# A gated cross-attention and FFN kernel: the weights' grid on VectorE alone, the gates as one row, and new orders

## The diff under test

Each weight piece is now rounded on VectorE by two instructions, max and then subtract, the second reading the first one's result; GpSimd has no part in it. The two gates come as one row of two numbers, on ScalarE's DMA queue, and TensorE spreads them over the 128 partitions by a product with ones after 15 zero products. The variance's epsilon is added by a tensor-tensor add in place of a tensor-scalar one. The row bound of a tile ("P") is a step of its own. The weighing of a tile can begin and end with any group, and the six orders are drawn anew: the first fills are those of context group 1, the weights' loads and rounding stand later, and the first two projections stand among the last hidden steps.

```diff
-    WARM = 22
+    WARM = 15
     SP_ORDER = steps("""
-        x0 c0:0 x1 c0:2 c0:3 c0:1 m0 m1 x2 c1:0 g x3 c1:2 c1:1 w0 c1:3 b2 w1 c2:0 m3 c2:1 w2 m2 b3 c2:3 w3 c2:2
-        c3:1 w4 c3:3 c3:0 w5 c3:2 o3 o1 o2 o4 o5 o0 o6 o7""")
+        x0 c0:1 c0:2 c0:0 c0:3 x1 m0 x2 c1:1 c1:2 m1 c1:3 x3 m2 c1:0 b2 w0 c2:1 c2:0 w1 b3 c2:3 c2:2 w2 m3
+        c3:0 c3:1 c3:3 w3 c3:2 w4 w5 o3 o1 o0 o4 o5 o2 o6 o7""")
...
     DVE_ORDER = steps("""
-        G0 X0 G1 C0:1 C0:0 C0:6 C0:4 C0:5 C0:3 X1 C0:2 G2 M0:0 M0:1 G3 C1:0 C1:1 X2 M1:0 T0:1 T0:0 C1:3 G4 C1:2
-        W0 C1:4 C1:5 M1:1 O0 T0:2 M2:0 T0:3 C1:6 D2:0 D2:1 M2:1 W1 T1:0 T1:1 D2:2 A0 T1:3 O1 X3 M3:0 U0 T1:2
-        M3:1 W2 T2:0 A1 T2:2 M4:0 T2:1 O3 D3:0 T3:1 D3:1 T2:3 O2 T3:3 C2:6 A2 T3:0 M4:1 M5:0 T3:2 X4 U1 O4 D3:2
-        T4:0 A3 U2 U3 T4:3 T4:2 M5:1 T4:1 W3 M6:0 T5:2 C3:6 T5:0 M6:1 A4 U4 M7:0 T5:1 O5 T5:3 M7:1 T6:0 A5 W4
-        T6:1 U5 O6 T6:2 T6:3 O7 H0 T7:0 A6 U6 T7:3 T7:2 T7:1 H1 W5 A7 U7 H2 H3 H4 H5 H6 H7 H8 H9 H10 H11 H12 H13
-        H14 Y0 H15 Y1 Y2 Y3 Y4 Y5 Y6 Y7""")
+        G0 C0:3 C0:2 X0 C0:5 C0:4 G1 C0:6 C0:0 C0:1 G2 M0:1 X1 M0:0 P0 C1:2 C1:3 M1:1 C1:4 T0:3 C1:5 O0 T0:1
+        T0:0 X2 G3 C1:6 M1:0 P1 C1:1 C1:0 M2:1 T0:2 M2:0 D2:1 A0 P2 T1:2 T1:1 G4 D2:0 D2:2 O1 T1:3 X3 O2
+        M3:0 T1:0 T2:3 T2:1 M3:1 P3 A1 W0 T2:0 M4:0 T2:2 X4 U1 U0 D3:0 T3:1 C2:6 D3:1 T3:0 A2 M4:1 T3:3 T3:2
+        P4 M5:0 W1 M5:1 T4:2 D3:2 P5 O3 A3 O4 T4:1 T4:3 W2 T4:0 M6:0 U2 C3:6 U3 W3 A4 T5:0 M6:1 T5:2 T5:3 P6
+        O5 W4 O6 T5:1 M7:1 M7:0 P7 U4 T6:0 A5 T6:3 U5 T6:2 W5 T6:1 H0 O7 T7:0 A6 T7:1 H1 H2 T7:2 U6 T7:3 A7
+        U7 H3 H4 H5 H6 H7 H8 H9 H10 H11 Y0 H12 H13 H14 Y1 H15 Y2 Y3 Y4 Y5 Y6 Y7""")
     POOL_ORDER = steps("""
-        F0 Z0:0 Z0:2 Z0:1 Z0:3 F1 Z1:1 Z1:0 F2 F3 I0 D2:0 I1 D2:2 D2:1 Q0 Z2:1 Z1:3 Z1:2 I2 D3:0 Z2:0 D3:1 Q1 Q2
-        Z2:3 Z2:2 D3:2 Q3 F4 I3 Z3:1 Q4 Z3:0 Z3:3 Z3:2 Q5 I4 Q6 Q7 I5""")
+        Z0:1 Z0:2 F0 Z0:0 Z0:3 F2 F1 Z1:0 Z1:1 D2:1 D2:0 F3 Z1:2 Z1:3 D2:2 Z2:0 Q1 Z2:1 Q0 F4 D3:1 D3:0 Z2:3
+        Z2:2 D3:2 Q3 Q2 Z3:0 Z3:3 Z3:2 Z3:1 Q5 Q4 Q6 Q7""")
     PE_ORDER = steps("""
-        X0 C0:1 C0:0 C0:4 C0:6 C0:5 S0:0 X1 C0:3 C0:2 S0:3 S0:2 S0:1 C1:1 C1:0 X2 S1:0 S1:1 S1:3 T0:1 T0:0 C1:3
...
-        H0 T6:2 V6:0 V6:1 T7:0 V6:2 V6:3 T7:1 T7:3 H1 T7:2 V7:0 V7:1 V7:2 V7:3 N2 H2 H3 H4 H5 N3 H6 H7 H8 H9 H10
-        H11 H12 H13 H14 H15 Y0 Y1 Y2 Y3 Y4 Y5 Y6 Y7""")
+        C0:3 C0:2 C0:5 X0 C0:4 S0:1 C0:0 C0:1 C0:6 S0:2 S0:3 S0:0 X1 C1:2 C1:3 S1:2 C1:4 S1:3 S1:0 C1:5 T0:3
...
+        T6:3 V5:1 H0 T6:2 H1 T6:1 V6:0 T7:0 V6:2 T7:1 V6:1 V6:3 H2 T7:2 V7:0 V7:1 T7:3 N2 V7:2 V7:3 H3 H4 H5
+        H6 N3 H7 H8 H9 H10 H11 Y0 H12 H13 H14 H15 Y1 Y2 Y3 Y4 Y5 Y6 Y7""")
...
-            def round_w(i):
-
-                pool.wait_ge(wg_ready, dve_w[("W", i)])
-                link(nc.gpsimd.tensor_tensor(ws[:, i % 2, :], ws[:, i % 2, :], wg[:, :], ALU.add))
-                nc.gpsimd.tensor_tensor(wq[:, i, :], ws[:, i % 2, :], wg[:, :], ALU.subtract).then_inc(w_ready, 1)
...
-                actor.wait_ge(g_in, 32)
-                nc.scalar.activation(tg[:], graw[:], ACT.Tanh).then_inc(tg_ready, 1)
+                actor.wait_ge(g_spread, 1)
+                nc.scalar.activation(tg[:], pv[:, 0:2], ACT.Tanh).then_inc(tg_ready, 1)
...
-                nc.vector.tensor_scalar(eps_[:, tiles[0]:tiles[-1] + 1], mv_[:, tiles[0]:tiles[-1] + 1, 1], EPS, None,
-                                        ALU.add).then_inc(var, 1)
+                nc.vector.tensor_tensor(eps_[:, tiles[0]:tiles[-1] + 1], mv_[:, tiles[0]:tiles[-1] + 1, 1],
+                                        eps[:, 0:len(tiles)], ALU.add).then_inc(var, 1)
...
-                nc.vector.tensor_scalar(wg[:, :], wg[:, :], GRID_MIN * 2.0 ** 20, None, ALU.max).then_inc(wg_ready, 1)
+                w = ws[:, i % 2, :]
+                nc.vector.scalar_tensor_tensor(out=w, in0=wg[:, :], scalar=GRID_MIN * 2.0 ** 20, in1=w,
+                                               op0=ALU.max, op1=ALU.subtract).then_inc(w_far, 1)
+                dve.wait_ge(w_far, dve_w[("W", i)])
+                nc.vector.scalar_tensor_tensor(out=wq[:, i, :], in0=wg[:, :], scalar=GRID_MIN * 2.0 ** 20, in1=w,
+                                               op0=ALU.max, op1=ALU.subtract).then_inc(w_ready, 1)
...
+            pe.wait_ge(ones_ready, 1)
+            pe.wait_ge(g_in, 32)
+            nc.tensor.matmul(pv[:, 0:2], ones[:, :], graw[:, :], start=True, stop=True).then_inc(g_spread, 1)
             pe.wait_ge(ident_ready, 1)
```

More of the change, by code:

```diff
@@ L76, in gated_cross_attention_ffn @@
     SP_ORDER = steps("""
-        x0 c0:0 x1 c0:2 c0:3 c0:1 m0 m1 x2 c1:0 g x3 c1:2 c1:1 w0 c1:3 b2 w1 c2:0 m3 c2:1 w2 m2 b3 c2:3 w3 c2:2
-        c3:1 w4 c3:3 c3:0 w5 c3:2 o3 o1 o2 o4 o5 o0 o6 o7""")
+        x0 c0:1 c0:2 c0:0 c0:3 x1 m0 x2 c1:1 c1:2 m1 c1:3 x3 m2 c1:0 b2 w0 c2:1 c2:0 w1 b3 c2:3 c2:2 w2 m3
+        c3:0 c3:1 c3:3 w3 c3:2 w4 w5 o3 o1 o0 o4 o5 o2 o6 o7""")
     ACT_ORDER = steps("""
-        K0 X0 R0:0 C0:1 C0:0 K1 R0:2 C0:6 C0:4 C0:5 R0:1 X1 C0:3 C0:2 B0 K2 R0:3 C1:1 X2 C1:0 E0 R1:1 T0:1 T0:0
@@ L81, in gated_cross_attention_ffn @@
[L81 to L85, removed]
-    DVE_ORDER = steps("""
-        G0 X0 G1 C0:1 C0:0 C0:6 C0:4 C0:5 C0:3 X1 C0:2 G2 M0:0 M0:1 G3 C1:0 C1:1 X2 M1:0 T0:1 T0:0 C1:3 G4 C1:2
-        W0 C1:4 C1:5 M1:1 O0 T0:2 M2:0 T0:3 C1:6 D2:0 D2:1 M2:1 W1 T1:0 T1:1 D2:2 A0 T1:3 O1 X3 M3:0 U0 T1:2
-        M3:1 W2 T2:0 A1 T2:2 M4:0 T2:1 O3 D3:0 T3:1 D3:1 T2:3 O2 T3:3 C2:6 A2 T3:0 M4:1 M5:0 T3:2 X4 U1 O4 D3:2
-        T4:0 A3 U2 U3 T4:3 T4:2 M5:1 T4:1 W3 M6:0 T5:2 C3:6 T5:0 M6:1 A4 U4 M7:0 T5:1 O5 T5:3 M7:1 T6:0 A5 W4
-        T6:1 U5 O6 T6:2 T6:3 O7 H0 T7:0 A6 U6 T7:3 T7:2 T7:1 H1 W5 A7 U7 H2 H3 H4 H5 H6 H7 H8 H9 H10 H11 H12 H13
-        H14 Y0 H15 Y1 Y2 Y3 Y4 Y5 Y6 Y7""")
+        K0 R0:1 C0:3 C0:2 C0:5 J X0 R0:2 C0:4 R0:0 C0:0 C0:1 C0:6 K1 B0 X1 R0:3 C1:2 C1:3 K2 E0 C1:4 C1:5
@@ new lines, in gated_cross_attention_ffn @@
+        T0:3 T0:1 X2 T0:0 R1:0 C1:6 B1 C1:1 C1:0 R1:1 T0:2 E1 K3 T1:2 T1:1 D2:1 T1:3 E2 X3 T2:1 W0 T1:0 D2:0
+        T2:3 K4 R1:2 D2:2 R1:3 T2:0 B2 T2:2 R2:0 X4 E3 R2:1 T3:1 C2:6 T3:0 W1 T3:3 T3:2 D3:1 E4 D3:0 R2:2
+        T4:2 W2 T4:1 R2:3 B3 L1 D3:2 T4:3 L0 T4:0 E5 R3:0 C3:6 W3 N0 T5:2 T5:3 T5:0 L2 L3 W4 E6 T5:1 R3:1
+        R3:2 N1 T6:0 R3:3 T6:3 E7 T6:2 W5 T6:1 H0 T7:0 H1 L5 T7:1 T7:2 H2 L4 T7:3 L6 N2 H3 H4 L7 H5 H6 N3 H7
+        H8 H9 H10 H11 H12 H13 H14 H15""")
+    DVE_ORDER = steps("""
+        G0 C0:3 C0:2 X0 C0:5 C0:4 G1 C0:6 C0:0 C0:1 G2 M0:1 X1 M0:0 P0 C1:2 C1:3 M1:1 C1:4 T0:3 C1:5 O0 T0:1
[4 more added lines that the diff above has]
+        U7 H3 H4 H5 H6 H7 H8 H9 H10 H11 Y0 H12 H13 H14 Y1 H15 Y2 Y3 Y4 Y5 Y6 Y7""")
@@ L103, in gated_cross_attention_ffn @@
-        H11 H12 H13 H14 H15 Y0 Y1 Y2 Y3 Y4 Y5 Y6 Y7""")
+        C0:3 C0:2 C0:5 X0 C0:4 S0:1 C0:0 C0:1 C0:6 S0:2 S0:3 S0:0 X1 C1:2 C1:3 S1:2 C1:4 S1:3 S1:0 C1:5 T0:3
+        S1:1 T0:1 V0:3 X2 T0:0 V0:1 C1:6 V0:0 S2:2 C1:0 C1:1 T0:2 S2:3 S2:1 S2:0 V0:2 T1:2 T1:1 S3:2 T1:3
+        S3:0 V1:1 S3:3 X3 T2:1 S3:1 T1:0 V1:3 T2:3 V1:2 V1:0 S4:1 T2:0 X4 S4:0 T2:2 V2:1 V2:3 S5:1 V2:0 C2:6
+        T3:1 T3:0 V2:2 T3:3 S4:2 S4:3 T3:2 S5:0 S5:3 S5:2 V3:2 T4:2 V3:1 V3:3 T4:1 V3:0 T4:0 S6:1 T4:3 S6:0
+        V4:2 C3:6 V4:1 V4:0 V4:3 N0 S6:2 T5:3 T5:2 S6:3 T5:0 S7:1 V5:0 S7:2 T5:1 S7:3 V5:2 S7:0 N1 V5:3 T6:0
@@ L115, in gated_cross_attention_ffn @@
     dve_m, dve_o, dve_a, dve_u = (counted(DVE_ORDER, c) for c in "MOAU")
-    dve_nb = {s: n + 1 for n, s in enumerate(s for s in DVE_ORDER if s[0] == "M" and s[2] == 1)}
+    dve_p = counted(DVE_ORDER, "P")
     dve_w, dve_h, dve_y = (counted(DVE_ORDER, c) for c in "WHY")
     act_b = counted(ACT_ORDER, "B")
-    pool_z, pool_d, pool_i, pool_f, pool_q = (counted(POOL_ORDER, c) for c in "ZDIFQ")
+    pool_z, pool_d, pool_f, pool_q = (counted(POOL_ORDER, c) for c in "ZDFQ")
     fills = [s for s in PE_ORDER if s[0] in "XCTN"]
@@ L130, in masked_by, with weighing @@
         return max(dve_m[("M", j, h)] for h in range(2))
+    def weighing(j):
+        return [s[2] for s in PE_ORDER if s[0] == "V" and s[1] == j]
     def turned_by(j):
@@ L181, in gated_cross_attention_ffn @@
         neg = sb("neg", [P, 1], f32)
-        graw = sb("graw", [P, 2], f32)
+        eps = sb("eps", [P, QT], f32)
+        graw = sb("graw", [1, 2], f32)
+        ones = sb("ones", [1, P], f32)
         tg = sb("tg", [P, 2], f32)
@@ L219, in gated_cross_attention_ffn @@
         dve_link = sem("dve_link")
+        ones_ready = sem("ones_ready")
+        g_spread = sem("g_spread")
         tg_ready = sem("tg_ready")
@@ L247, in gated_cross_attention_ffn @@
         w_ready = sem("w_ready")
-        wg_ready = sem("wg_ready")
+        w_far = sem("w_far")
         h_full = sem("h_full")
@@ L359, in load_w @@
                 if i >= 2:
-                    sp_eng.wait_ge(w_ready, pool_i[("I", i - 2)])
+                    sp_eng.wait_ge(w_ready, dve_w[("W", i - 2)])
                 if i < 4:
@@ L367, in load_w @@
```

(38 more changed lines are left out.)

## The program it belongs to

```python
def reference(x, ctx, mask, g_xattn, g_ffn, w_gating, w_linear):
    # x (4, 256, 256), ctx (4, 1601, 256), mask (4, 1601): all float32 but the mask
    q = layernorm(x)
    scores = einsum('bsd,bmd->bsm', q, ctx) / 16            # D = 256
    attn = softmax(where(mask[:, None, :], scores, -1e30))
    out = where(any(mask, -1)[:, None, None], einsum('bsm,bmd->bsd', attn, ctx), 0)
    x = x + tanh(g_xattn[0]) * out
    # FFN: operands cast to float8 e4m3, hidden size 1024, results in bfloat16
    h = layernorm(x)
    act = gelu(qdot(h, w_gating[0])) * qdot(h, w_gating[1])
    return x + tanh(g_ffn[0]) * qdot(act, w_linear)
```

## The kernel as it stood

| what | before |
|---|---|
| time, median of 3 runs | 129.25 us (128.34 to 129.93) |
| profiled execution: time, span | 130.21 us, 128.4 us |
| TensorE (PE) busy | 120.5 us, 94% |
| VectorE (DVE) busy | 92.7 us, 72% |
| ScalarE (ACT) busy | 90.6 us, 71% |
| GpSimd (POOL) busy | 86.9 us, 68% |
| of it the weights' add and subtract, 12 instructions | 28.6 us |
| chain that ended last, by engine | PE 66%, DVE 19%, ACT 9%, issue 3% |

### Profiler output for the unedited kernel

The page is one execution under the profiler, slowest core; times in us unless marked ns, Lnnn a source line. Parts: engine busy times, 40 slices in busy tenths (PEclk is TensorE's granted clock), DMA queues, the critical chain, the costliest instruction groups (busy, mean ns, idle before and its releaser), DMA issues.

```text
span 128.4 us, 2510 instructions
## 1 busy us (share of the span) xinstructions
PE 120.5 (94%) x846; PEld 103.4 (81%) x846; DVE 92.7 (72%) x209; ACT 90.6 (71%) x142; POOL 86.9 (68%) x68
## 2 busy tenths in 40 slices
PE   6969999999998999999999999999997999999970
PEld 4748879989987998988999798999895984446850
DVE  2174899998999966993999954682864947777650
ACT  3199998999399999419799782597935839765000
POOL 3259642899579999999993999996599508800000
PEclk9999999999999999999999999999999999999999
DMA  3996299979991999267400330073000000000055
GB/s 77 378 307 176 80 397 302 163 114 158 354 358 63 176 169 147 54 205 256 162 5 0 65 121 0 5 224 105 0 0 5 3 0 0 0 0 0 0 165 167
DMA packets 33924, 15.93 MB, mean 124 GB/s; under 512 B 25716, under 2 KB 32632, under 8 KB 33912
## 3 DMA queue, kind: packets, MB, share of 16 engines
q1 hardware_dynamic: 33912, 15.77, 46.2%
HBM read 14.72 MB, written 1.05 MB: 123 GB/s over the span
## 4 chain that ended last, share of the span: by engine, by line
PE 66%; DVE 19%; ACT 9%; issue 3%; DVEq 0%; ACTq 0%
PE pv L755 16%; PE pv L759 8%; PE ring L724 7%; PE scores L779 7%; PE ring L795 5%; PE scores L737 5%; PE scores L741 5%; PE scores L742 5%; PE pv L801 4%; DVE sp L617 3%; DVE pT_lo L599 3%; DVE cr L607 3%; DVE wg L645 2%; ACT bias L506 2%; DVE cTl_a L599 2%
## 5 line engine op out<-in xcount | busy, mean ns | idle before, releaser
L599 DVE TENSOR_TENSOR pT_lo<-ring,pT_hi 128x512 fp32r<-128x512 f32 (+1 forms) x32 | 18.2, 582 | 8.2 <-ACT pT_hi L480 8.2
L480 ACT ACTIVATE pT_hi<-ring 128x512 fp32r<-128x512 f32 (+1 forms) x32 | 15.5, 507 | 11.4 <-PE ring L724 7.8
L422 POOL TENSOR_TENSOR chl_a<-cn,chl_a 128x1024 fp32r<-128x1024 f32 x8 | 19.2, 2399 | 6.4 <-ACT chl_a L495 6.4
L755 PE MATMUL pv<-chl_a,pT_hi 128*128 128x256 f32 x128 | 18.5, 287 | 0.6 <-DVE xs L640 0.6
L617 DVE CUSTOM_DVE_ANT_0 sp<-scores,bias 128x1024 f32<-128x1024 f32 (+1 forms) x16 | 15.7, 983 | 2.9 <-PE scores L742 1.8
L755 PEld LDWEIGHTS pv<-chl_a,pT_hi 128*128 128x128 f32 x128 | 16.4, 189 | 1.1 <-DVE xs L640 0.8
L422 POOL TENSOR_TENSOR chl_b<-cn,chl_b 128x1024 fp32r<-128x1024 f32 (+1 forms) x8 | 13.1, 1637 | 5.2 <-ACT chl_b L495 4.8
L724 PE MATMUL ring<-ident,sp 128*128 128x128 f32 (+1 forms) x104 | 15.7, 273 | 0.8 <-DVE pT_lo L599 0.8
L515 ACT ACTIVATE sp<-sp,nb,sc 128x1601 f32<-128x1601 f32 x8 | 13.8, 1725 | 1.6 <-DVE nb L624 1.6
L436 POOL TENSOR_TENSOR ws<-ws,wg 128x1024 f32<-128x1024 f32 x6 | 14.3, 2386 | 0.6 <-DVE wg L645 0.6
L437 POOL TENSOR_TENSOR wq<-ws,wg 128x1024 bf16<-128x1024 f32 x6 | 14.3, 2386 | 0.5
(11 more groups left out here) (78 smaller groups left out, 277.7 us busy)
## 6 DMA issues: line engine op xcount, KB each, us to landing
cn<-in_ctx_dram SPq DMA_DIRECT2D x12, 512.0 KB, 5.3
cb<-in_ctx_dram SPq DMA_DIRECT2D x16, 192.0 KB, 4.2
ws<-in_L_ffn_w_gating_dram SPq DMA_DIRECT2D x4, 512.0 KB, 5.4
ws<-in_L_ffn_w_linear_dram SPq DMA_DIRECT2D x2, 512.0 KB, 3.8
out_dram<-xs SPq DMA_DIRECT2D x8, 128.0 KB, 1.8
mrow<-in_mask_BxS_bk_dram SPq DMA_DIRECT2D x4, 200.1 KB, 5.8
xs<-in_x_dram SPq DMA_DIRECT2D x1, 512.0 KB, 6.3
cn<-in_ctx_dram SPq DMA_DIRECT2D x4, 65.0 KB
```

The source lines that it names most:

```text
L422: nc.gpsimd.tensor_tensor(chl(b, g)[0:parts, :, D:2 * D], cn[0:parts, t0:t1, :], chl(b, g)[0:parts, :, 0:D].bitcast(f32), ALU.subtract).th ...
L480: nc.scalar.activation(dst, bank_view(f, size), ACT.Copy, scale=-FOLD if f[0] == "X" else 1.0).then_inc(hi_ready, 1)
L599: nc.vector.tensor_tensor(dst, bank_view(f, size), hi.bitcast(f32), ALU.subtract).then_inc(freed, 1)
L755: nc.tensor.matmul(pv[:, 0:D], pT_hi[0:parts, t, :], ctx[0:parts, t - t0, D * part:D * (part + 1)], start=(t == 0 and part == 0), stop=False)
```

## Forecast, written ahead of the run

TensorE was taken to bound the kernel; 1.0 us from the start, about 1.3 us before 41 us and 0.7 us around the last attention tiles summed to minus 3.0 us, so 126.3 us, between 123.8 and 128.8.

## On the chip

Run time went up by 4.4%.

| what | before | after |
|---|---|---|
| time, median | 129.59 us, 4 runs (128.34 to 130.12) | 135.03 us, 4 runs (134.26 to 136.16) |
| ratio of the times, 95% interval | 1 | 1.0441 (1.032 to 1.0562) |
| profiled execution: time, span | 130.21 us, 128.4 us | 136.16 us, 134.3 us |
| VectorE busy | 92.7 us, 72% | 112.9 us, 84% |
| GpSimd busy | 86.9 us, 68% | 63.1 us, 47% |

What follows compares the result with a forecast made beforehand.

Steps and rivals of the forecast that it cites:

- TensorE bounds the kernel and GpSimd's work on the weights is as good as free: Whole kernel: TensorE busy for 94% of the span; removing GpSimd's 28.6 us of add and subtract buys little by itself.
- VectorE gains 6 to 9 us of work, at 1.1 to 1.3 us an instruction: Weight rounding on VectorE: twelve new instructions take 13 to 16 us in place of 7.0 us for the old bounds.
- the swing of the old bound: Old one-instruction bound on VectorE: 0.68 us once, 1.92 us another time, both on the chain; looks like waiting for GpSimd.
- The row that gave the price: Profile row for instructions of the new kind: 0.68 us for 512 columns, hence 1.1 to 1.3 us at 1,024.
- The added work hides after 41 us, where VectorE has time free: Most added VectorE work falls after 41 us and should hide; between 75 and 100 us alone VectorE has 10 us free.
- Seven zero products fewer give 1.0 us: Kernel start: 1.5 us saved, 0.5 taken back by the gates' product and the wait for first context pieces: minus 1.0.
- Fewer bounds and the new orders give 2.0 us more: Before 41 us, two bounds fewer give back about 1.3 us; around the last attention tiles, new orders give 0.7 us.
- The rival that was named: Last attention tiles: TensorE waits for delayed low parts of transposed exponentials, 132 us; slower by over 2% given chance 0.06.

## Afterwards

### Why the prediction was wrong

The main cause: the two instructions that make the weights' grid on VectorE exclude GpSimd's instructions and are excluded by them, so that twelve instructions of 1.22 us when alone (14.6 us) held VectorE for 23.9 us. All nine of the long ones, five in the changed kernel and four in the old one with the pair put in, began inside one of GpSimd's subtractions. The grid left out, the changed kernel took 128.94 us, 0.5% over the kernel before; with two block transposes of 1.24 us in place of each pair, work of the same size that waits for nothing, 129.20 us, 0.7% over; with the pair itself 135.03 us, 4.4% over. The pair put into the old kernel alone made it 4.0% longer.

The loss arises at the pairs that meet GpSimd: against the kernel with transposes the same steps come 1.4 us late at the first pair, before it has run, and 7.0 us late at the fourth, and between them stand three pairs of 4.7, 5.9 and 4.3 us in place of 2.5. The waits reach TensorE also through the other engines: ScalarE stood still for 2.66 us until the second pair was done, GpSimd's low parts of the context came late by it, and TensorE had a gap of 2.0 us. A full VectorE by itself was no loss: with the transposes it was busy for 24.2 of the 25 us from 75 to 100 us, with the pair for 24.1, and TensorE had 194 products there in place of 162.

- **TensorE bounds the kernel and GpSimd's work on the weights is as good as free.** Right for the kernel before: with the grid left out of it on VectorE and GpSimd it took 128.66 us, 0.3% from its full time. After the change TensorE no longer bounds it alone: VectorE has 40% of the chain that ended last, TensorE 36%.
- **VectorE gains 6 to 9 us of work, at 1.1 to 1.3 us an instruction.** This is the term that failed. The size of one left alone was right (1.21 to 1.25 us in the trace). But beside GpSimd single ones took 2.57 to 3.45 us, and the gain was 23.9 - 7.0 = 16.9 us. The forecast had read the swing of the old bound, 0.68 to 1.92 us, as a wait for GpSimd, and then priced the new instructions as if they had none. The row that gave the price, 0.68 us for 512 columns, was of an instruction that reads one operand from PSUM and one from SBUF; the new ones read both from SBUF, and GpSimd still subtracts the context's low parts, 2.4 us a piece, beside four of the six pairs.
- **The added work hides after 41 us, where VectorE has time free.** Right for the plain work and wrong for what came: 14.9 us of transposes in the same places cost 0.26 us. In a run with two tensor-scalar instructions in place of each pair, 0.68 us each when alone, waits made them 15.2 us in all, about the transposes' total, and the kernel took 130.26 us, 1.1% over the kernel before against the transposes' 0.7%, which is no difference clear of noise. The real pair's 23.9 us were about 9 us more than either, and from 25 to 100 us VectorE had 3.5 us idle beside the transposes: that much more no longer hides.
- **Seven zero products fewer give 1.0 us.** They became 1.5 us shorter, but the first fill waited for its context piece and started 0.3 us earlier (5.40 us against 5.71, in one profiled execution of each kernel).
- **Fewer bounds and the new orders give 2.0 us more.** Nothing of it showed: the old kernel did not get faster with all six bounds and GpSimd's part left out (128.66 us, 0.3% over the full one), and without a grid the new orders took 128.94 us. With the old orders and the pair alone the time was 133.27 us, so the new orders did not cause the loss either.
- **The rival that was named: VectorE's added work makes the low parts of the exponentials late, and the time is 132 us.** Its direction is what happened, at 135.0 us, and a chance of 0.06 for a loss of over 2% was too low for a kernel in which the bound's swing had been read as a wait. Its reason is half right. Work of the same size without waits was nearly free; and while the low parts and the mask step hold 7% each of the chain that ended last, TensorE's waits for these low parts grew only from 0.5 us without a grid to 1.3 us, and the gaps of 2.0 and 0.9 us were for GpSimd's low parts of the context. Part of the difference is TensorE's clock: after two idle microseconds at 75 us its granted clock was 0.56 and then 0.87 for three microseconds each, about 1.7 us of full-speed time.

The page "SBUF — State Buffer" of the Trainium skill, in its section "Who interferes with whom", says that VectorE's second pair of ports is GpSimd's only one, that an instruction of VectorE in one of the modes that use both pairs takes turns with GpSimd's for the whole instruction, and that one with two SBUF inputs contends with those of GpSimd that read SBUF. By that rule the pair waits, the fast tensor-scalar too, and an instruction with one SBUF input outside those modes does not. The traces agree: 1.23 us or up to 3.45, 0.68 or up to 2.77, and block transposes of 1.24 us in the mean.

What stays open: how the difference between transposes and pair, 0.7% against 4.4% or about 4.8 us, divides among VectorE's own waits, GpSimd's (it was busy for 63.1 us after the change, 56.9 us without a grid), ScalarE's and the clock. No run took one of these away alone. Nor was it tried to place the pairs where GpSimd stands still; at 91 us one stood so by chance, all but its first 0.2 us, and took 2.5 us.

### What to carry to other kernels

Before work moves from GpSimd to VectorE, look at the spread of single instructions, not the mean: one that takes 0.7 us here and 2.0 there may be waiting for the neighbour, and what replaces it with two operands in SBUF may wait as well, as it did here. Take the price from a row with the same operands in the same memories. Price such an instruction at its own time plus what is left of the neighbour's instruction that it may meet, and ask whether the engine has room for that sum, and who waits for its end. Work on an engine that stands nowhere on the chain, like GpSimd's 28.6 us here, may be worth nothing when it is taken away.

### What was not expected of the hardware

- The wait works both ways. GpSimd's small power step took 0.55 us alone and 1.47 and 1.53 us when it began during a pair; its subtractions of the turned context, 2.2 to 2.4 us, grew to 2.9 and 3.4 us.
- Small instructions can wait as long as large ones. Adding epsilon to 128 x 1 numbers took 0.16 us as a tensor-tensor instruction when alone and 1.70 us at 56.95 us of the changed kernel, behind GpSimd's subtraction:

```profile
56.95 1.70 DVE L583 TENSOR_TENSOR ve<-mv,eps 128x1 f32<-128x1 f32 x1
...
59.24 0.16 DVE L583 TENSOR_TENSOR ve<-mv,eps 128x1 f32<-128x1 f32 x1
```

As a tensor-scalar instruction on 128 x 1 it was 0.154 us in the mean of ten in the kernel before, where GpSimd was busier. Made tensor-tensor, the step waited more, 7.8 us in place of 3.3 us in all thirteen, though with no effect on the time that could be measured.
